# A gated FFN with a quantised down projection: the quantiser's limits moved behind its rounding

### What is the reference?

```python
def act_quant(x):
    scale = 127.0 / jnp.clip(jnp.max(jnp.abs(x), axis=-1, keepdims=True), 1e-05, None)
    return jnp.clip(jnp.round(x * scale), -128.0, 127.0) / scale
...
h = x * (scale[:, None, :] * jax.lax.rsqrt(ms + EPS))
u = h @ up_w.T
val, gate = jnp.split(u, 2, axis=-1)
h = val * jax.nn.gelu(gate, approximate=False)
y = act_quant(h) @ weight_quant(down_w).T
return y + x
```

### What was edited?

The limits are applied after the rounding, in place on the f16 tile, in all batches. In the last batch ScalarE rounds pairs 1, 3 and 5 in place of 1, 3, 5 and 7, VectorE rounds the others, and the limit of a pair is issued two pairs behind its scale. TensorE waits for one semaphore, raised by the limit, for every pair.

```diff
--- before.py
+++ after.py
@@ -53,6 +53,7 @@
     DOWN_AFTER = {9: 0, 11: 1, 13: 2, 14: 3}
     STAGED_AT = {0: 0, 1: 1, 3: 2, 5: 3}
     BY_TILE_FROM = 6
+    ROUNDED_ON_ACT = [1, 3, 5]
     MAX_GROUPS = [(0, 4), (4, 4), (8, 4), (12, 3), (15, 1)]
     MAX_OPS = 2 * len(MAX_GROUPS) - 1
     MAX_AFTER = {s + n - 1: j for j, (s, n) in enumerate(MAX_GROUPS)}
@@ -241,10 +242,10 @@
         dq_ready = sem("dq_ready")
         qscale_psum = sem("qscale_psum")
         q_scaled = sem("q_scaled")
-        q_clipped = sem("q_clipped")
+        q_rounded = sem("q_rounded")
         q_ready = sem("q_ready")
         magic_added = sem("magic_added")
-        q_ready_act = sem("q_ready_act")
+        q_rounded_act = sem("q_rounded_act")
         y_psum = sem("y_psum")
         y_done = sem("y_done")
         xres_loaded = [sem(f"xres_loaded{i}") for i in range(2)]
@@ -377,13 +378,13 @@
 
             def add_magic(u, i):
                 pair = h_tiles(u, 2 * PAIR_ORDER[i], 2)
-                act.wait_ge(q_clipped, PAIRS * u.i + (i + 1))
+                act.wait_ge(q_scaled, PAIRS * u.i + (i + 1))
                 act.activation(pair, pair, ACT.Copy, bias=MAGIC).then_inc(magic_added, 1)
 
             def q_round(u, i):
-                act.wait_ge(magic_added, (i + 1) // 2)
+                act.wait_ge(magic_added, ROUNDED_ON_ACT.index(i) + 1)
                 act.activation(q_of(u, i), h_tiles(u, 2 * PAIR_ORDER[i], 2), ACT.Copy, bias=-MAGIC)\
-                   .then_inc(q_ready_act, 1)
+                   .then_inc(q_rounded_act, 1)
 
             squares(0)
             w_high(0)
@@ -436,7 +437,7 @@
                         x_high(b + 1, XPREP_AT[s])
             for s in range(FT):
                 gelu(FINAL, s)
-            for i in range(1, PAIRS, 2):
+            for i in ROUNDED_ON_ACT:
                 add_magic(FINAL, i)
                 q_round(FINAL, i)
 
@@ -543,15 +544,20 @@
                 dve.tensor_tensor(pair, pair, S[:, u.cols].unsqueeze(1).to_broadcast([P, 2, len(u.tiles) * P]),
                                   ALU.mult).then_inc(q_scaled, 1)
 
+            def q_round(u, i):
+                dve.wait_ge(q_scaled, PAIRS * u.i + (i + 1))
+                dve.tensor_scalar(q_of(u, i), h_tiles(u, 2 * PAIR_ORDER[i], 2), MAGIC, MAGIC, ALU.add, ALU.subtract)\
+                   .then_inc(q_rounded, 1)
+
             def q_clip(u, i):
-                pair = h_tiles(u, 2 * PAIR_ORDER[i], 2)
-                dve.wait_ge(q_scaled, PAIRS * u.i + (i + 1))
-                dve.tensor_scalar(pair, pair, QMAX, QMIN, ALU.min, ALU.max).then_inc(q_clipped, 1)
-
-            def q_round(u, i):
-                dve.wait_ge(q_clipped, PAIRS * u.i + (i + 1))
-                dve.tensor_scalar(q_of(u, i), h_tiles(u, 2 * PAIR_ORDER[i], 2), MAGIC, MAGIC, ALU.add, ALU.subtract)\
-                   .then_inc(q_ready, 1)
+
+                if u is not FINAL:
+                    dve.wait_ge(q_rounded, PAIRS * u.i + (i + 1))
+                elif i in ROUNDED_ON_ACT:
+                    dve.wait_ge(q_rounded_act, ROUNDED_ON_ACT.index(i) + 1)
+                else:
+                    dve.wait_ge(q_rounded, PAIRS * LAST + i + 1 - sum(j < i for j in ROUNDED_ON_ACT))
+                dve.tensor_scalar(q_of(u, i), q_of(u, i), QMAX, QMIN, ALU.min, ALU.max).then_inc(q_ready, 1)
 
             def y_out(u, t, bank, res, stage):
                 dve.wait_ge(dq_ready, u.i + 1)
@@ -563,8 +569,8 @@
 
                 if s < PAIRS:
                     q_scale(prev, s)
+                    q_round(prev, s)
                     q_clip(prev, s)
-                    q_round(prev, s)
                 if prev is not BEFORE and s - 1 in DOWN_AFTER:
                     staged_out(prev, DOWN_AFTER[s - 1])
 
@@ -677,15 +683,16 @@
                 hidden(FINAL, s)
                 behind(BEFORE, s)
             quant_scale(FINAL)
-            for i in range(PAIRS + 1):
-                if i < PAIRS:
-                    q_scale(FINAL, i)
+            for i in range(PAIRS):
+                q_scale(FINAL, i)
                 if i in STAGED_AT:
                     staged_out(BEFORE, STAGED_AT[i])
-                if i < PAIRS:
-                    q_clip(FINAL, i)
-                if i > 0 and i % 2:
-                    q_round(FINAL, i - 1)
+                if i not in ROUNDED_ON_ACT:
+                    q_round(FINAL, i)
+                if i >= 2:
+                    q_clip(FINAL, i - 2)
+            for i in range(PAIRS - 2, PAIRS):
+                q_clip(FINAL, i)
             dve.wait_ge(x_loaded, 16 * B)
             for t in range(TT):
                 y_out(FINAL, t, LASTY[t], xin[:, t, :], ytail[:, t, :])
@@ -842,10 +849,7 @@
                 down(FINAL, t, LASTY[t], (s, s + 1), 2 * PAIR_ORDER[0], 2 * PAIR_ORDER[-1] + 1)
 
             for i in range(PAIRS):
-                if i % 2:
-                    pe.wait_ge(q_ready_act, i // 2 + 1)
-                else:
-                    pe.wait_ge(q_ready, PAIRS * LAST + i // 2 + 1)
+                pe.wait_ge(q_ready, PAIRS * LAST + i + 1)
                 if i < BY_TILE_FROM:
                     for t in range(TT):
                         final_pair(i, t)
```

### Where does the old version spend its time?

The page is one execution under the profiler, slowest core; times in us unless marked ns, Lnnn a source line. Parts: engine busy times, 40 slices in busy tenths (PEclk is TensorE's granted clock), DMA queues, the critical chain, the costliest instruction groups (busy, mean ns, idle before and its releaser), DMA issues.

```text
span 842.0 us, 10873 instructions
## 1 busy us (share of the span) xinstructions
PE 821.7 (98%) x4113; PEld 395.6 (47%) x4113; DVE 510.6 (61%) x687; ACT 222.6 (26%) x337; POOL 9.7 (1%) x17
## 2 busy tenths in 40 slices
PE   5998999999999999999999999999999999999997
PEld 4554544444445444444444444444444444444443
DVE  6799875854368335883258632685347832686367
ACT  5887842210032101320023110321003200011113
POOL 1000000000000000000000000000000000000000
PEclk9999999999999999999999999999999999999999
DMA  4821102001020002000020000200111000200012
GB/s 164 349 100 52 50 1 76 1 1 50 26 75 0 25 25 100 0 0 25 25 100 0 0 31 31 87 0 0 50 51 49 0 25 25 100 1 1 1 50 76
DMA packets 18932, 38.30 MB, mean 45 GB/s; under 512 B 1496, under 2 KB 2016, under 8 KB 18400
## 3 DMA queue, kind: packets, MB, share of 16 engines
q1 hardware_dynamic: 18896, 38.02, 12.8%
q10 hardware_dynamic: 16, 0.00, 0.0%
HBM read 29.63 MB, written 8.39 MB: 45 GB/s over the span
## 4 chain that ended last, share of the span: by engine, by line
PE 90%; DVE 8%; ACT 1%; DMA 1%; issue 1%; SPq 0%; DVEq 0%
PE V L738 13%; PE V L736 13%; PE V L737 13%; PE G L736 12%; PE G L737 12%; PE G L738 12%; PE Y L760 11%; PE X L701 1%; DVE whl L490 1%; DVE h L543 1%; DVE mpart L519 1%; DVE inv_w L476 1%; DMA xin<-in_x_dram 1%; PE Y L711 1%; DVE h L505 1%
## 5 line engine op out<-in xcount | busy, mean ns | idle before, releaser
L505 DVE SCALAR_TENSOR_TENSOR h<-V,c_all,g 128x512 f32<-128x512 f32 (+1 forms) x128 | 95.9, 749 | 286.9 <-PE V L738 269.9
L375 ACT ACTIVATE g<-G,c_all 128x512 f32<-128x512 f32 x128 | 87.7, 686 | 475.1 <-PE G L738 472.2
L736 PE MATMUL G<-xT,wT 128*128 (+1 forms) x512 | 194.5, 380 | 1.7 <-ACT dT L424 1.7
L737 PE MATMUL G<-xT,wT 128*128 (+1 forms) x512 | 194.5, 380 | 0.0
L738 PE MATMUL G<-xT,wT 128*128 (+1 forms) x512 | 194.3, 379 | 0.0
L736 PE MATMUL V<-xT,wT 128*128 (+1 forms) x512 | 194.2, 379 | 0.0
L738 PE MATMUL V<-xT,wT 128*128 (+1 forms) x512 | 194.2, 379 | 0.0
L737 PE MATMUL V<-xT,wT 128*128 (+1 forms) x512 | 194.2, 379 | 0.0
L760 PE MATMUL Y<-dT,q 128*128 128x512 f16 x448 | 101.3, 379 | 0.3 <-DVE whl L559 0.3
L519 DVE TENSOR_REDUCE mpart<-h 128x512 f32<-128x2048 f32 (+2 forms) x32 | 80.0, 2501 | 1.1
L738 PEld LDWEIGHTS G<-xT,wT 128*128 128x128 f16 x512 | 50.1, 98 | 60.5 <-issue 0.3
(11 more groups left out here) (116 smaller groups left out, 433.0 us busy)
## 6 DMA issues: line engine op xcount, KB each, us to landing
wst<-in_L_cond_up_w_dram SPq DMA_DIRECT2D x16, 512.0 KB, 4.4
xin<-in_x_dram SPq DMA_DIRECT2D x8, 1024.0 KB, 5.4
xres<-in_x_dram SPq DMA_DIRECT2D x28, 256.0 KB, 4.1
out_dram<-whl SPq DMA_DIRECT2D x28, 256.0 KB, 2.0
q<-in_L_cond_down_w_dram SPq DMA_DIRECT2D x2, 1024.0 KB, 9.7
xin<-in_x_dram SPq DMA_DIRECT2D x4, 256.0 KB, 5.7
dw<-in_L_cond_down_w_dram SPq DMA_DIRECT2D x1, 1024.0 KB, 9.8
h<-in_L_cond_down_w_dram SPq DMA_DIRECT2D x1, 1024.0 KB, 9.7
```

Source lines behind the costliest of these rows:

```text
L375: act.activation(g[:, s % 2, u.cols], G[s % 2][:, u.cols], ACT.Gelu, scale=c_of(u.b, s, 1))\
L505: dve.scalar_tensor_tensor(out=h_tiles(u, s, 1).rearrange("p n t -> p (n t)"), in0=V[s % 2][:, u.cols], scalar=c_of(u.b, s, 0), in1=g[:, s ...
L736: pe.matmul(bank[:, u.cols], high, xT_tile(u.b, 0, k, u.cols), start=(k == 0), stop=False)
L737: pe.matmul(bank[:, u.cols], high, xT_tile(u.b, 1, k, u.cols), start=False, stop=False)
```

### How long did it take before?

| | |
|---|---|
| time, median of 3 | 843.68 us |
| the profiled execution's own time | 843.58 us |
| its span | 842.0 us |
| TensorE busy | 821.7 us (98%), 4113 matmuls |
| VectorE busy | 510.6 us (61%) |
| ScalarE busy | 222.6 us (26%) |
| scale, `h` 128x1024 f32, 64 of them | 77.5 us, 1212 ns each |
| limit, 128x1024 f32, 64 of them | 44.4 us, 693 ns each |
| round on VectorE, f32 to f16, 56 into `q` | 38.9 us, 694 ns each |
| granted TensorE clock | 1.0 of full speed |

### What was expected?

The prediction took TensorE's work in the last batch as the bound, with 1.93 us at most to give back ahead of its last two pairs. It summed 843.68 - 1.9 = 841.8 us, 841.2 to 843.1 in 8 of 10 cases.

### What happened to the run time?

The edit hardly moved the run time (-0.24%).

The changed kernel takes 841.15 us (840.34 to 841.76, 11 runs), the kernel before 843.15 us (842.19 to 844.05, 11 runs): ratio 0.9976, 95% interval 0.9967 to 0.9985. That is 2.0 us faster, with 1.3 to 2.8 inside the interval.

A forecast was written before the change was run, and what follows sets the result against it.

The forecast's parts named there:

- The bound: Only the program's end, in the last batch, can move; a faster quantiser can give back at most 1.93 us.
- The price of the f16 limit: On VectorE, the f16 clip costs an estimated 0.43 us, following at 0.34, if its cost goes by bytes.
- The schedule: Last batch: pair 5 ready at 830.9, pairs 6 and 7 by 831.6; TensorE arrives at 831.11 and 832.84.
- The rival that the limit's cost goes by elements and not by bytes: Last batch: f16 clip at 0.69, pair 5 ready at 832.4, last stretch at 834.3, gain only 0.45 us.
- the base of the last sum: Time of the whole kernel before, taken as 843.68 us, less the 1.9 gain, giving 841.8 us.
- The slower case: VectorE blocked waiting for ScalarE's rounded pair, if ScalarE takes over 2 us longer per pair: about 844.5 us; chance 0.04.

### Why the time fell by 2.0 us, and why the prediction was still off

The main cause is TensorE's one long idle stretch in the last batch, which the cheaper f16 limit and its place behind the rounding close. Before, it stood still for 1.93 us between the sixth pair of the down projection and the last two, until ScalarE had rounded pair 7: 12.29 us from the first pair's matmuls to the last two pairs', 10.36 us after, the bare 12 x 0.86 us of the matmuls. The medians fell by 2.0 us (1.3 to 2.8). Counted from the end of batch 0, which leaves out most of the scatter between executions, the profiled execution took 714.9 us before and 712.9 after.

- The bound: only the end could move, and by 1.93 us at most. Right. With the new quantiser in the other seven batches alone VectorE was busy 14.4 us less and the kernel took 843.29 us against 843.12, and the 695.39 us from the end of batch 0 to the last batch's first pair stayed as they were. There VectorE's shorter work became waiting for TensorE, whose matmuls set the pace (98% busy).
- The price of the f16 limit: forecast 0.43 us, on the assumption that it goes by bytes. Right: 427 ns over the 56 limits of the other batches, 418 over the last batch's eight. But both its source and its output are f16. The rounding, which reads f32 and writes f16, took 694 ns like an f32 operation, so fewer bytes on the output side alone gained nothing. With the fixed part taken from the f32 rows (693 ns for 1,024 elements a partition, 1220 for 2,048, so 0.17 us), 427 ns leaves 0.25 ns an element against 0.51 in f32. The Trainium skill, "VectorE: DVE Perf Modes", section "Mode 4×_2P — both tricks at once", has four 16-bit elements a cycle for such an operation; the trace, which shows times and not cycles, fits it with twice the f32 rate.
- The schedule: pair 5's limit was forecast to end at 830.9 on the clock of the profile before (its terms add up to 830.8). It ended at 829.61 in a profile whose last batch starts 1.23 us earlier, so at 830.84; TensorE came for it 0.28 us later. Pairs 6 and 7 were forecast by 831.6, and came at 830.28 + 1.23 = 831.5.
- The rival that the limit's cost goes by elements and not by bytes (0.69 us, gain 0.45 us) fell with that price. Its mechanism is real: with the f16 limit issued twice in the last batch, 0.67 us a pair, TensorE stood still ahead of pairs 3, 4 and 5 for 1.80 us in all and the kernel took 842.72 us, within the noise of the kernel before.
- What the parts are worth: with pair 7's rounding alone moved to VectorE the gap shrank by 0.98 us (842.62 us; the times alone don't resolve it). With the new limit and pair 7 left on ScalarE the gap closed wholly (841.34 us). The limit, cheaper and behind the rounding, is enough; the two gains don't add, since the gap holds only 1.93 us. How much of the limit's part is its price, and how much the new order, wasn't tried apart. Two runs narrow it down, both with pair 7 on VectorE. In the old order, with f32 limits 0.60 us apart, 0.95 us of the gap were left; in the new order, with the limits at 0.67 us a pair, TensorE stood still for 1.80. The six limits up to pair 5's at 0.07 us more explain 0.4 of that difference, an estimate; with limits at 0.60 us the new order would then still leave 1.4 us, more than the old one. So with pair 7 on VectorE the price is what makes the new order pay. With pair 7 on ScalarE it stays open.
- The step that failed is the base of the last sum, the 843.68 us in "843.68 - 1.9 = 841.8 us, 841.2 to 843.1". The 1.9 was measured at 2.0 in the medians and at 1.93 in the traces; the 843.68, a median of three runs, lay 0.5 us above the kernel's level. Over 11 runs the kernel before took 843.15 us, over 33 runs 843.12, with single runs from 842.07 to 845.0. The changed kernel's 841.15 lies 0.05 us below the range, because its lower end left 0.6 us for scatter, about the error of the base alone. From 843.15 the same sum gives 841.25, and a range from 840.65 that holds the measured time. Much of that scatter lies ahead of the changed work: over six profiled executions the end of batch 0 came between 125.86 and 127.33. The first transfer of x varies too, with ScalarE waiting 3.11 to 4.55 us for it, but the one with the shortest wait did not reach the end of batch 0 first (126.78); what else makes up the scatter is open.
- The slower case, in which VectorE's in-order wait for a pair rounded on ScalarE blocks it, didn't come up: its two operations took 2.15 us a pair as before, and no limit of the changed kernel waited for them.

### What carries over to other kernels?

On an engine that isn't the bottleneck, cheaper work is worth only the idle time that it removes from the bottleneck: find that gap first (here 1.93 us in 842), and cap the gain with it. When a limit or other elementwise step can commute with a rounding to f16, put it behind; it then reads and writes half the bytes (693 ns became 427). A helper engine can also start a step sooner, but what that is worth by itself was not measured here. State an absolute forecast from a base with its own scatter: where the gain is 0.24%, three runs of the base are not enough. Where much of the scatter lies in an early part that the change doesn't touch, measure from a mark behind it in the traces: from there to the last batch's pairs all six profiled executions agreed to 0.01 us over 695.

### What did the runs show of the hardware?

An in-place minimum and maximum on 128x1024 f16 in SBUF took VectorE 427 ns where the f32 one took 693; the next independent operation started 0.33 to 0.34 us after its start, against 0.60. Reading f32 and writing f16 gained nothing: 694 ns, against 693 for f32 to f32.
